# Vision tower on one core: the stages between the last window keys and the experts, rearranged

### What is the reference?

```python
pe = conv(pixel_values, conv_w, stride 14)             # 64 x 6 x 6 patches, 256 channels
red = mean over each 3x3 window                        # 64 x 4 x 256
q = _ln(red) @ la_wq;  k_, v_ = _ln(win) @ la_wkv      # nine keys and values per window, 8 heads
agg = softmax(q * scale . k_) . v_
local_out = red + agg @ la_proj_w + la_proj_b
gq = _ln(cls) @ ga_wq
gk, gv = _ln(local_out) @ ga_wkv
gagg = softmax(gq * scale . gk over the 4 tokens) . gv
cls_out = cls + gagg @ ga_proj_w + ga_proj_b
patch_out = local_out @ mod_w + mod_b
h = concat([cls_tok, patch_out, cls_out])              # 64 x 6 x 256
h = h + attention(_layernorm(h), Wq, Wk, Wv, alibi, causal) @ Wp + bp
h = h + top2_of_8_experts(_layernorm(h), gate_w, gate_up_w, down_w)
```

### What was edited?

What it does, by stage:

- Value products and sums of the local attention all run on VectorE (`VSTEPS` 5; before, GpSimd had five of the eleven). The last group's scores are taken position by position.
- The second tile's query (`window_query_turn(1)`) is placed between the key tiles 10 and 11; before, behind tile 13.
- The aggregate goes to two banks, one for each half of the channels. `red + bias` is added in PSUM by an identity matmul, and the local rows stay in PSUM; their transpose is made by matmuls of its own instead of a transposition of the rows.
- `mod` rows, class rows and the output projection with their biases are sums in PSUM (`ROW_BANK`); layer norms read PSUM. The residual is a second computation of the row sum in the same bank, under the projection. Four of the normalisations, and the first tile's normalisation for the class attention, run on ScalarE with scale and bias (`nmr` = -mean * rstd from GpSimd).
- Class scores have one patch token per partition: `gs` is 128 x (4 x 8); each partition holds scores of its own token and of the others of the image, by a copy of 64 columns behind `poolT`. Values are rows, and the sum over tokens is a matmul with `both_halves`.
- All query-key products of the six-token attention run on VectorE, in another order; steps are counted by block.
- Fewer filler matmuls (`keep_clock`): 2 in place of 8.

```diff
-VSTEPS = 4
+VSTEPS = 5
-QKV = {"qkv_cls": (4, (0,)), "qkv0": (7, (1, 2)), "qkv1": (3, (3, 4)), "qkv_pool": (4, (5,))}
+QKV = {"qkv_cls": (7, (0,)), "qkv0": (0, (1, 2)), "qkv1": (0, (3, 4)), "qkv_pool": (4, (5,))}
-MOD_BANK = (6, 1)
-LO_BANK = (3, 0)
+LOT_BANK = (2, 4)
+LO_BANK = (3, 5)
+ROW_BANK = (6, 7, 5)
...
+            def local_rows(wt):
+                for c in range(CC):
+                    wait_copied(pe, c, f"agg{wt}")
+                b = LO_BANK[wt]
+                for c in range(CC):
+                    mm = pe.matmul(bank[b][:, 0:C], aggT[:, c, :], proj[:, c, :], start=False, stop=(c == CC - 1))
+                mm.then_inc(filled[b], 1)
...
+            def patch_sum(wt, more):
+                b = ROW_BANK[wt]
+                pe.matmul(bank[b][:, 0:C], ident, brow("mod_b"), start=True, stop=False)
+                wait_copied(pe, LOT_BANK[wt], f"loT{wt}")
+                for c in range(CC):
+                    mm = pe.matmul(bank[b][:, 0:C], loT[:, wt, c, :], mod[:, c, :], start=False, stop=(c == CC - 1 and not more))
+                return mm
...
+            def global_scores(wt):
...
+                for other in range(2):
+                    r = 2 * wt + other
+                    for c in range(CC):
+                        mm = pe.matmul(bank[3][:, r * HL:(r + 1) * HL], poolT[:, c, wt, other * B:other * B + P], u[:, c, :],
+                                       start=(c == 0), stop=(c == CC - 1))
...
+            def global_aggregate():
...
+                        mm = pe.matmul(bank[2][:, m * B:(m + 1) * B], gprod[:, wt, m * P:(m + 1) * P], both_halves[:, :],
+                                       start=(wt == 0), stop=(wt == 1))
...
+            def out_begin(j):
+                wait_normed(pe, f"in{j}")
+                if j < 2:
+                    patch_sum(j, True)
+                else:
+                    class_sum(True)
+                pe.matmul(bank[ROW_BANK[j]][:, 0:C], ident, brow("bp"), start=False, stop=False)
...
-            keys_values_group(3)
+            keys_values(GT * 3)
+            keys_values(GT * 3 + 1)
+            window_query_turn(1)
+            keys_values(GT * 3 + 2)
+            window_query(1)
             turn_group(5)
             pe.wait_ge(tok_rest_in, 16)
             class_query()
-            keys_values(GT * 4)
-            keys_values(GT * 4 + 1)
-            window_query_turn(1)
-            keys_values(GT * 4 + 2)
-            window_query(1)
-            keys_values(GT * 5)
+            keys_values_group(4)
             class_keys()
-            keys_values(GT * 5 + 1)
-            keys_values(GT * 5 + 2)
+            keys_values_group(5)
...
             tail_agg(0, range(GT))
-            tail_proj(0)
+            local_begin(0)
+            local_rows(0)
+            local_columns(0)
+            local_begin(1)
+            patch_rows(0)
             pe.wait_ge(att_in, 16)
             pe.wait_ge(tok_cols, 1)
             qkv("qkv_cls")
-            tail_agg(1, (*range(2 * GT, NW), *range(GT)))
-            tail_lo(0)
-            tail_proj(1)
-            tail_mod(0)
-            tail_lo(1)
+            tail_agg(1, (*range(GT), *range(2 * GT, NW)))
             tail_pool(0)
-            tail_mod(1)
+            local_rows(1)
+            local_columns(1)
+            global_scores(0)
+            turn_in(0)
             tail_pool(1)
...
-            pe.wait_ge(gstep, 5)
-            two_chunk(7, "gproj", gaggT, gproj)
-            keep_clock(6, 4)
+            global_values(0)
+            global_scores(1)
+            global_values(1)
+            tile_qkv(0, "qkv0")
+            patch_rows(1)
+            global_aggregate()
+            class_rows()
+            turn_in(1)
+            tile_qkv(1, "qkv1")
             turn_in(2)
             tile_qkv(2, "qkv_pool")
+            out_begin(0)
+            out_begin(1)
+            out_begin(2)
...
+            window_weights(0)
+            window_mean(1)
             turned_lo(4)
...
+            value_products(0, 0)
+            value_products(0, 1)
             turned_lo(5)
+            value_sums(0, 1, 2)
+            value_products(0, 2)
+            value_sums(0, 2, 4)
...
             window_scores(1, 0)
             window_scores(1, 1)
...
-            window_scores(1, 2)
+            position_scores(2 * GT)
+            position_scores(2 * GT + 1)
+            position_scores(2 * GT + 2)
             score_maximum(1)
...
             window_weights(1)
-            second_tile_products()
-            local_out(0)
-            pool_normalise(0)
-            local_out(1)
-            pool_normalise(1)
-            patch_out(0)
-            in_normalise(0)
-            patch_out(1)
+            value_products(1, 0)
+            value_products(1, 1)
+            value_sums(1, 1, VSTEPS + 2)
+            value_products(1, 2)
+            local_moments(0)
+            row_moments(0)
...
```

More of the change, by code:

```diff
@@ L93 @@
 LNS = ["conv0", "conv1", "conv2", "conv3", "red0", "conv4", "class", "conv5", "red1",
-       "pool0", "pool1", "in0", "in1", "in2", "mid0", "mid1", "mid2"]
-NORMED = [name for name in LNS if not name.startswith("conv")]
+       "pool0", "in0", "pool1", "in1", "in2", "mid0", "mid1", "mid2"]
+NORMED = ["red0", "class", "red1", "in2", "mid2"]
+ACT_NORMED = ["in0", "in1", "mid0", "mid1"]
+SHIFTED = ["pool0", *ACT_NORMED]
 KV_BANKS = 4
-MOD_BANK = (6, 1)
-LO_BANK = (3, 0)
+LOT_BANK = (2, 4)
+LO_BANK = (3, 5)
@@ L106 @@
[L106 to L110, removed]
+    [f"conv{i}" for i in range(TILES) if CONV_BANK[i] == 0] + ["agg0", "agg1", "poolT1", "qkv0", "qkv1"],
@@ new lines @@
+    [f"conv{i}" for i in range(TILES) if CONV_BANK[i] == 1] + ["clsT", "gq", "u", "agg0", "agg1", "poolT1", "in2", "ctx2", "mid2"],
+    [f"conv{i}" for i in range(TILES) if CONV_BANK[i] == 2] + ["turn0", "turn1", "turn2", "redT0", "turn3", "turn4", "redT1", "turn5",
+                                                            "loT0", "poolT0", "in0", "gagg", "in1", "in2", "router"],
+    ["turn0", "turn1", "turn2", "q0", "turn3", "turn4", "q1", "turn5", "lo0", "gs", "ctx0", "mid0"],
+    [f"kv{i}" for i in range(0, TILES, KV_BANKS)] + ["loT1", "gv", "qkv_pool", "ctx1", "mid1"],
@@ L111 @@
+    [f"kv{i}" for i in range(1, TILES, KV_BANKS)] + ["lo1", "wp2"],
+    ["bv"] + [f"kv{i}" for i in range(2, TILES, KV_BANKS)] + ["wp0"],
+    ["wkv_mean"] + [f"kv{i}" for i in range(3, TILES, KV_BANKS)] + ["qkv_cls", "wp1"],
 ]
@@ L295, in tower_kernel @@
         tok_cols = sem("tok_cols")
-        base_done, hb_done = sem("base_done"), sem("hb_done")
-        att_step, aexp_done = sem("att_step"), sem("aexp_done")
-        qk_dve, qk_pool = sem("qk_dve"), sem("qk_pool")
+        base_done, h_full, halves_done = sem("base_done"), sem("h_full"), sem("halves_done")
+        att_step, aexp_done = [sem(f"att_step{k}") for k in range(3)], [sem(f"aexp_done{k}") for k in range(3)]
+        qk_dve = sem("qk_dve")
         route_step, rexp_done = sem("route_step"), sem("rexp_done")
@@ L538, in tail_agg @@
                         pe.wait_ge(vprod_step, VSTEPS)
[L539 to L542, removed]
+                    elif wt == 1 and i % GT == 0:
+                        pe.wait_ge(vprod_step, VSTEPS + 3 + i // GT)
                     for c in range(CC):
-                        mm = pe.matmul(bank[0][:, c * P:(c + 1) * P], vprod[:, n, c * P:(c + 1) * P], ident,
-                                       start=(i == 0 and c == 0), stop=(i == len(pieces) - 1 and c == CC - 1))
@@ L560, in tail_pool, with local_part @@
-            def tail_pool(wt):
-                wait_normed(pe, f"pool{wt}")
-                turn(2, f"poolT{wt}", [poolnorm[:, wt, c * P:(c + 1) * P] for c in range(CC)])
+                        mm = pe.matmul(bank[c][:, 0:P], vprod[:, n, c * P:(c + 1) * P], ident,
+                                       start=(i == 0), stop=(i == len(pieces) - 1))
+                        if i == len(pieces) - 1:
+                            mm.then_inc(filled[c], 1)
+            def local_part(wt, m):
+                pe.matmul(bank[LOT_BANK[wt]][:, m * P:(m + 1) * P], redb[:, wt, m * P:(m + 1) * P], ident, start=True, stop=False)
@@ new lines, in local_begin @@
+            def local_begin(wt):
+                pe.wait_ge(redb_done, wt + 1)
+                b = LO_BANK[wt]
+                wait_free(pe, b, f"lo{wt}")
+                pe.matmul(bank[b][:, 0:C], ident, redb[:, wt, :], start=True, stop=False)
+                b = LOT_BANK[wt]
+                wait_free(pe, b, f"loT{wt}")
+                local_part(wt, 0)
+            def local_rows(wt):
+                for c in range(CC):
+                    wait_copied(pe, c, f"agg{wt}")
+                b = LO_BANK[wt]
+                for c in range(CC):
+                    mm = pe.matmul(bank[b][:, 0:C], aggT[:, c, :], proj[:, c, :], start=False, stop=(c == CC - 1))
+                mm.then_inc(filled[b], 1)
@@ new lines, in local_columns @@
+            def local_columns(wt):
```

(132 more changed lines are left out.)

414 lines of the change are left out of this document (184 added, 230 removed).

### What does the profiler show before the change?

How to read it: one execution, slowest core, us unless ns; L and a number is a source line. 1 busy time by engine, 2 the same in 40 slices (tenths; PEclk the granted TensorE clock), 3 DMA queues, 4 the chain that set the end, 5 groups by cost and what they waited for, 6 DMA issues and landing times.

```text
span 228.2 us, 3936 instructions
## 1 busy us (share of the span) xinstructions
PE 204.4 (90%) x1332; PEld 188.9 (83%) x1332; DVE 158.9 (70%) x363; ACT 101.4 (44%) x225; POOL 86.9 (38%) x94
## 2 busy tenths in 40 slices
PE   2899999999999956878598889999999999999983
PEld 2898979897987746646387789999999999999983
DVE  2565972829697888578987599577856786867641
ACT  3754491835354541335131177283718371717120
POOL 0027083546337934164644314333323333333200
PEclk9999999999999997999889999999999999999999
DMA  6999910001920000000000004271534152400004
GB/s 221 362 395 371 341 39 0 6 0 30 401 123 0 1 0 3 0 0 0 1 3 0 0 0 156 124 276 39 241 101 174 30 246 84 192 0 0 3 0 69
DMA packets 4890, 23.01 MB, mean 101 GB/s; under 512 B 694, under 2 KB 2444, under 8 KB 3724
## 3 DMA queue, kind: packets, MB, share of 16 engines
q1 hardware_dynamic: 3960, 21.26, 26.1%
q10 hardware_dynamic: 916, 1.58, 2.0%
HBM read 22.44 MB, written 0.39 MB: 100 GB/s over the span
## 4 chain that ended last, share of the span: by engine, by line
PE 74%; DVE 14%; ACT 4%; issue 3%; DMA 2%; POOL 1%; ACTq 0%; DVEq 0%
PE bank L749 25%; PE bank L762 15%; PE bank L424 11%; PE bank L501 7%; PE bank L439 3%; DMA raw<-xa 2%; PE bank L639 2%; DVE kv_rows L1218 2%; PE bank L448 2%; PE bank L648 1%; DVE vprod L350 1%; PE bank L544 1%; DVE stats L1178 1%; PE bank L662 1%; PE bank L481 1%
## 5 line engine op out<-in xcount | busy, mean ns | idle before, releaser
L749 PE MATMUL bank<-split 128*128 128x322 f32 x384 | 59.2, 314 | 0.7 <-DVE vprod L1549 0.7
L749 PEld LDWEIGHTS bank<-split 128*128 128x128 f32 x384 | 57.6, 188 | 0.9 <-issue 0.9
L1163 POOL TENSOR_TENSOR split<-raw,split 128x256 fp32r<-128x256 f32 x32 | 28.9, 905 | 56.7 <-DVE split L1502 56.7
L762 PE MATMUL bank<-split 128*128 128x256 f32 x288 | 36.1, 283 | 0.6 <-DVE split L1555 0.6
L762 PEld LDWEIGHTS bank<-split 128*128 128x128 f32 x288 | 35.4, 192 | 0.8 <-DVE split L1555 0.8
L424 PE MATMUL bank<-split 128*128 128x256 f32 (+1 forms) x225 | 28.3, 284 | 1.0 <-DVE split L1277 1.0
L424 PEld LDWEIGHTS bank<-split 128*128 128x128 f32 (+1 forms) x225 | 27.5, 191 | 1.5 <-DVE split L1277 1.4
L501 PE MATMUL bank<-split 128*128 128x512 f32 x108 | 26.9, 399 | 0.0
L1049 POOL TENSOR_TENSOR rstd<-veps,mhalf 128x1 f32<-128x1 f32 (+2 forms) x17 | 14.2, 836 | 30.0 <-DVE veps L1185 30.0
L1016 ACT ACTIVATE vprod<-bank 128x322 f32<-128x322 f32 x32 | 13.9, 435 | 24.4 <-PE bank L749 24.4
L1549 DVE TENSOR_TENSOR vprod<-bank,vprod 128x322 f32<-128x322 f32 x32 | 15.7, 491 | 11.7 <-PE bank L749 8.0
(11 more groups left out here) (163 smaller groups left out, 279.9 us busy)
## 6 DMA issues: line engine op xcount, KB each, us to landing
raw<-ffn_w SPq DMA_DIRECT2D x8, 1536.0 KB, 6.3
raw<-xa SPq DMA_DIRECT2D x5, 768.0 KB
tok<-tok_w SPq DMA_DIRECT2D x1, 1536.0 KB, 12.2
tok<-tok_w SPq DMA_DIRECT2D x1, 776.0 KB, 6.4
raw<-xa ACTq DMA_DIRECT2D x1, 576.0 KB, 5.6
raw<-xb SPq DMA_DIRECT2D x6, 96.0 KB
att<-att_w SPq DMA_DIRECT2D x1, 488.0 KB, 13.6
raw<-conv_w SPq DMA_DIRECT2D x1, 384.0 KB, 5.7
```

Source lines behind the costliest of these rows:

```text
L749: mm = pe.matmul(bank[b][:, 0:NCOL], aws[:, q, pw, a:a + P], ms[:, px, c, FIRST:ROWS], start=(c == 0 and m == 0), stop=(c == CC - 1 and m ...
L762: mm = pe.matmul(bank[b][:, 0:C], hids[:, px, s * FQ + q, a:a + P], bws[:, s, pw, q * C:(q + 1) * C], start=(q == 0 and m == 0), stop=(q = ...
L1163: pool.tensor_tensor(bws[:, s, LO, q * C:(q + 1) * C], b_raw[:, s, q, :], bws[:, s, HI, q * C:(q + 1) * C].bitcast(F32), ALU.subtract).the ...
```

### What were the times without the change?

| | |
|---|---|
| time, median of 3 (range) | 230.04 us (228.61 to 232.4) |
| profiled execution: own time, span | 230.04 us, 228.2 us |
| busy share PE / DVE / ACT / POOL | 90% / 70% / 44% / 38% |
| first expert matmul of the chain | 130.86 us |
| slices (5.7 us each) with PEclk below 9 tenths | two of 40, at 8 tenths each, from 86 to 97 us or so: see the row below |

### What was expected?

No engine was taken as full: a chain of waits across VectorE, TensorE, GpSimd and ScalarE set the time before the experts. About 0, -5 and -2.5 us summed to about -7.5 us: 222.5 us, range 217 to 229.

### Did it help?

Run time went up by 0.99%.

| | before | after |
|---|---|---|
| time, median of 12 (range) | 230.14 us (228.61 to 232.46) | 233.55 us (230.69 to 234.79) |
| ratio after / before, 95% interval | | 1.0099 (1.0052 to 1.0145) |
| profiled execution: own time, span | 230.04, 228.2 us | 230.69, 228.9 us |
| busy share PE / DVE / ACT / POOL | 90 / 70 / 44 / 38% | 92 / 66 / 46 / 32% |

The changed kernel is slower, by 1% in the ratio and 1.5% in the medians: the ratio leaves out executions more than 1.5% above the shortest of their kernel, the medians count all. Its executions spread with the granted TensorE clock: the profiled one, the shortest of the twelve, has a mean clock of 0.985, like the profile before; the longest ones have 0.963 to 0.971.

A forecast was written before the change was run, and what follows sets the result against it.

The forecast's parts named there:

- the way to the second aggregate: First part, up to the second tile's aggregate: VectorE's added work offset by savings, sum about 0, at best -1 us.
- -5 us for the class attention: Second part, second tile's local row to class row: 16.1 us before, some 10 us counted for the same links.
- from the class row to the first expert matmul: Third part, 20.7 us before: fewer adds, GpSimd's product share gone, VectorE waits less; -2.5 us.
- VectorE's remaining work and the last hops make some 18 us: Class row to first expert: the length expected in place of 20.7 us, giving the -2.5 us.
- The relief that VectorE was to get: First part: without GpSimd beside VectorE's products, about 3.5 us come back against about +4.8 us of added work.
- The -1.5 us for six matmuls instead of twelve: First part: only six matmuls, not twelve (2.94 us), are left behind the last value product.
- the second query's turn: First part, ahead of the last six key tiles: may hold TensorE 2 to 3 us, but VectorE is later.
- the case for the other side: VectorE's 4.8 us unpaid, TensorE stalls at query turn, low clock reaches first experts: 236 us; chance of slower 0.07.

The follow-up runs named there:

- a second profile: The changed kernel run once more with no edit: median 232.58 us, ratio to before 1.0083; its profiled execution took 233.56 us.

### Why was the prediction wrong?

Forecast was 222.5 us, as 0 for the way to the second aggregate (the second tile's value products, summed on TensorE), -5 us for the class attention, which ends at the class row, and -2.5 us from the class row to the first expert matmul. Measured were 233.55 against 230.14 us.

- **The main cause of the outcome: the stage from the class row to the experts became longer, not shorter, and its gaps on TensorE let the clock fall just where the experts begin.** The stage took 20.6 us before and 27.8 us after (28.6 in an execution nearer to the median), which consumed all that the class attention had gained. The granted clock was 0.50 from 128 to 134 us, where it had been 1.00. Five filler matmuls put into two gaps of 1.01 and 1.45 us brought the changed kernel from 232.58 to 228.86 us by the medians (2.6 us by the ratios), no longer slower than before (ratio 0.9972, interval 0.9919 to 1.0024). At that full clock the stage still took 26.33 us. So some 5.7 us of its growth are work and order, which use up the 5.6 us that the class attention gained; the half clock is the rest, and what makes the kernel slower than before.
- **The step that failed: "VectorE's remaining work and the last hops make some 18 us".** This was forecast for the way from the class row to the experts, and only VectorE was counted there. The work had moved to TensorE and to its order: 5.2 us of matmuls, 3.9 of them row sums computed a second time and the rest bias, stood between the query-key-value matmuls and the first context turn (the turn of the attention's result). Leaving out the 3.9 us shortened the stage by 2.1 us (28.64 to 26.52 us) and the time by 2.3 us in the medians (232.58 to 230.27; 1.4 us by the ratios), and then GpSimd's value product ended last. By the traces, from the class row to the start of the last query-key-value matmuls 3.30 us became 4.92, from there to the end of the last output projection 11.83 became 14.33, and from there to the experts 5.48 became 8.59: together +7.2 us. In the last piece the normalisation goes over GpSimd and ScalarE (0.28 and 0.57 us) in place of one VectorE operation of 0.41 us, the moments of two tiles wait behind the split of the first, and two fillers between routers whose inputs are there take 1.91 us at half clock, where the same two took 1.03 us before. These three were read from the trace; the first was not tried, the other two only together with other edits.
- **The class attention, -5 us, was right as a length.** From the second aggregate to the class row 17.97 us became 12.40, the same in every profile of the changed kernel: short reductions over 128 partitions in place of long ones over 8, no expanding matmul, no bias adds in VectorE's queue. No run takes these reasons apart. Part of the gain was moved and not saved: the second tile's query-key-value matmuls stood ahead of the class row (105.49 against 110.11 us) and now stand behind it (104.58 against 102.78 us), and the chain that ended last now goes over them and not through the class row.
- **The way to the second aggregate, about 0 with VectorE as the later one, was right in size only where the clock held behind the query turn (29.98 to 29.62 us; 30.99 where it fell) and wrong in its reason.** The relief that VectorE was to get for its five added products and sums (of nine in all) came: a product beside GpSimd took 2.53 us, and takes 0.96 alone. The -1.5 us for six matmuls instead of twelve behind the last product was misread: six stand there in both kernels (twelve rows of the trace, two for each), and the 2.94 us came from a clock of 0.62 from 88 to 92 us; in the changed kernel 24 such rows take 2.69 us at 1.00. And the second query's turn, forecast to hold TensorE for 2 to 3 us at no cost, held it for 2.56 us on the path: the chain that ended last runs on TensorE from this wait to the aggregate. With that turn back in its old place the aggregate came after 28.08 us, and the kernel took 231.05 us (the changed kernel 232.58 us; their ratios to before, 1.0034 and 1.0083, have intervals that overlap).
- **The clock was named, in the case for the other side (with fewer fillers the low clock reaches the first experts, 236 us), and given too little weight.** No term of the sum stood for it. In the old profile the low clock lay at 89 to 92 and 113 to 116 us, ahead of the experts. What the forecast missed is that fewer fillers leave gaps right ahead of work that TensorE bounds. Six fillers taken out of the old kernel alone cost it 1.7 us by the medians (230.10 to 231.77 us; ratio 1.0049, interval 1.0008 to 1.0090).
- With the query's turn back, the five fillers, the row sums left out and the end of the stage reordered, the kernel took 226.24 us, about half of the forecast gain. The residual is missing from that kernel, so it shows what can be had at most from these edits and is no version to use.

The Trainium skill, "SBUF — State Buffer", section "SBUF: two separate sides", says that VectorE, in an operation with two inputs in SBUF, and a GpSimd operation that reads SBUF share a pair of ports by an exclusive lock held for a whole instruction. The traces agree in so far as the product takes 2.53 us beside GpSimd and 0.96 us without it; the lock itself they do not show.

### What carries over to other kernels?

Moving work off a full engine is not done when that engine's sum is right: write down for the engine that takes the work what now stands ahead of its next urgent instruction, since it runs its list in order. Before shortening a stage in front of a TensorE-bound loop, look where the gaps on TensorE will come to lie, and compare the granted clock of the loop's first microseconds, not only the time at which it starts. A filler matmul belongs into a gap that TensorE waits out anyway; the same filler ahead of work whose inputs are already there is a cost (1.91 us at half clock and 1.03 at full clock here, by the trace; not tried by itself).

### What did the runs show of the hardware that was not expected?

- The clock fell to half (1.2 of 2.4 GHz) at about 127.5 us, behind gaps of 1.01 and 1.45 us (TensorE busy 1.49 of 4.00 us from 122 to 126 us), and in a second profile at about 69 us behind a single wait of 2.55 us; in the first profile the same wait of 2.56 us left the clock at 1.00. The Trainium skill, "TensorE: Matmul & The Clock Gate", section "What's actually happening", says that the clock of the array depends on how busy it has been; the traces agree, with 0.50 behind the gaps and 1.00 in the same place once they were filled.
- The half clock then stayed while TensorE was full: from 128 to 134 us in the first profile of the changed kernel, and to 137 us in the second. The executions of this kernel lie 4 us apart (230.69 to 234.79 us), and the mean clock goes with the time: 0.985 in the shortest, 0.963 to 0.968 in the longest three.
- The first 72 matmul rows of the experts took 11.74 us at clock 1.00, in the old kernel and in the filled one (with a wait of 0.65 us on VectorE in them), and 12.4 to 13.5 us where a part of them ran at half clock.
